# Graph attention on eight cores: four of 33 neighbour masks made on VectorE, the flag test behind the last products, stage orders set anew

**Profiler page.** One profiled execution on the slowest core, in us unless ns is written; L12 is line 12 of the kernel. 1 busy time (PEld: TensorE's weight loads), 2 busy tenths in 40 slices (PEclk: granted clock), 3 DMA queues, 4 the chain that ended last, 5 costly groups with the idle time before them and its releaser, 6 DMA issues.

```text
span 165.6 us, 2336 instructions; the slowest of 8 cores (162.7 to 165.6 us)
## 1 busy us (share of the span) xinstructions
PE 98.7 (60%) x530; PEld 57.8 (35%) x530; DVE 113.7 (69%) x499; ACT 116.4 (70%) x176; POOL 95.6 (58%) x203
## 2 busy tenths in 40 slices
PE   0060661719425497787566647967788697884710
PEld 0000220103213166324232233733357696774600
DVE  6978789889782726885696488797797598650300
ACT  8527624998970698999779997799993676863210
POOL 7970017000676686878878853888687778832210
PEclk9999998555975559759999995799999699999555
DMA  5999889999999999999999999995101010001010
GB/s 145 264 327 312 289 266 364 330 342 368 332 306 335 324 350 331 354 328 337 314 333 338 337 325 314 366 327 197 40 0 41 2 36 17 14 20 29 13 29 28
DMA packets 7800, 37.78 MB, mean 228 GB/s; under 512 B 1681, under 2 KB 2891, under 8 KB 3652
## 3 DMA queue, kind: packets, MB, share of 16 engines
q1 hardware_dynamic: 6456, 35.41, 63.2%
q0 software_dynamic: 1248, 2.12, 5.2%
q10 hardware_dynamic: 76, 0.03, 0.1%
HBM read 37.42 MB, written 0.52 MB: 229 GB/s over the span
## 4 chain that ended last, share of the span: by engine, by line
DMA 48%; DVE 12%; POOL 11%; issue 9%; PE 6%; ACT 6%; SPq 4%; POOLq 0%; DVEq 0%; ACTq 0%
DMA adj_ring<-adj 45%; ACT mask_ring L720 4%; DMA wT<-work 3%; POOL work L634 3%; POOL root L646 3%; SPq L493 2%; DVE work L1005 1%; DVE V L874 1%; DVE bn L993 1%; POOL diag L675 1%; ACT work L743 1%; PE bank L1337 1%; DVE work L1016 1%; PE bank L1326 1%; PE bank L1346 1%
## 5 line engine op out<-in xcount | busy, mean ns | idle before, releaser
L720 ACT ACTIVATE mask_ring<-adj_ring,neg_half 127x2048 bf16<-127x2048 int32 x32 | 63.6, 1997 | 22.1 <-DMA adj_ring<-adj 18.3
L1243 PE MATMUL bank<-mask_ring,pack_w 128*128 128x512 bf16 x128 | 43.4, 477 | 38.0 <-ACT mask_ring L720 28.9
L634 POOL DMA_INDIRECT work<-x,idx x39 | 40.7, 1044 | 25.3 <-DVE idx L987 15.3
L1243 PEld LDWEIGHTS bank<-mask_ring,pack_w 128*128 128x128 bf16 x128 | 12.2, 114 | 60.0 <-ACT mask_ring L720 37.0
L874 DVE MAX8 V<-bank 128x8 f32<-128x64 f32 (+2 forms) x72 | 15.7, 282 | 6.1 <-PE bank L1243 4.9
L743 ACT ACTIVATE work<-work,shift,root 128x128 f32<-128x128 f32 x39 | 16.2, 483 | 1.7 <-POOL shift L648 1.6
L993 DVE BATCH_NORM_STATS2 bn<-work 128x6 f32<-128x128 f32 x39 | 9.4, 281 | 6.5 <-DMA work<-x,idx 5.4
L1316 PE MATMUL bank<-xT,w_z 128*128 128x384 f32 (+2 forms) x26 | 12.2, 555 | 1.0 <-ACT xT L752 1.0
L1326 PE MATMUL bank<-diag,work 127*128 127x127 f32 (+2 forms) x78 | 12.0, 291 | 1.2 <-issue 1.1
L646 POOL TENSOR_TENSOR root<-root,power 128x3 f32<-128x3 f32 (+2 forms) x13 | 12.0, 919 | 1.1
L1326 PEld LDWEIGHTS bank<-diag,work 127*128 127x128 f32 x78 | 10.8, 207 | 2.5 <-issue 2.4
(11 more groups left out here) (166 smaller groups left out, 207.9 us busy)
## 6 DMA issues: line engine op xcount, KB each, us to landing
adj_ring<-adj SPq DMA_DIRECT2D x32, 1024.0 KB
work<-x,idx POOLq DMA_INDIRECT x39, 7.1
x_own<-x_rows SPq DMA_DIRECT2D x1, 576.0 KB, 17.5
out<-x_own SPq DMA_DIRECT2D x7, 63.5 KB
adj_ring<-adj_heavy SPq DMA_DIRECT2D x1, 384.0 KB
adj_ring<-adj_heavy SPq DMA_DIRECT2D x1, 256.0 KB
mask_ring<-cell_no ACTq DMA_DIRECT2D x7, 4.0 KB
w_sb<-w SPq DMA_DIRECT2D x1, 64.0 KB, 16.6
```

Source lines behind the costliest of these rows:

```text
L634: pool.indirect_dma_start(out=G[:, e, :], out_offset=None, in_=x[:, :], in_offset=bass.IndirectOffsetOnAxis(ap=idx[:, e:e + 1], axis=0), b ...
L720: nc.scalar.activation(mask_ring[rows, q % RING, :], adj_ring[rows, q % RING, :], ACT.Sign, bias=neg_half[rows, 0:1]).then_inc(act_mask, 1)
L1243: last = nc.tensor.matmul(packed[h % HALVES][:, :], pack_w[:, second * (PACK // 2) + k, :], mask_ring[:, q % RING, k * BANK:(k + 1) * BANK ...
```

**Timings so far.**

| what | value |
|---|---|
| time, median of 3 runs | 167.8 us (167.76 to 169.49) |
| the profiled execution's own time | 167.36 us |
| its span on the slowest core (core 4) | 165.6 us; the 8 cores 162.7 to 165.6 |
| PE busy | 98.7 us (60%) |
| DVE busy | 113.7 us (69%) |
| ACT busy | 116.4 us (70%) |
| POOL busy | 95.6 us (58%) |
| DMA | 37.78 MB, mean 228 GB/s over the span |
| chain that ended last, by engine | DMA 48%, DVE 12%, POOL 11%, issue 9%, PE 6%, ACT 6%, SPq 4% |
| largest line of that chain | DMA adj_ring<-adj 45% |
| L720, the 32 masks on ACT | 63.6 us busy, 1,997 ns each |

**Computes.**

```python
h = maximum(layernorm(x), 0)                      # (8192, 128)
s = h @ W
e = leaky_relu((s @ a_src)[:, None] + (s @ a_dst)[None, :], 0.2)
valid = (adj > 0) & (s.sum(axis=1) != 0)[None, :]
att = where(valid, softmax(where(valid, e, -1e9), axis=1), 0)
L = valid.sum(axis=1)
attention = where(att >= 1e-4, att, 0) * L[:, None]
attention = where((att.max(axis=1) > 1e-4)[:, None], attention, 0)
out = x + elu(s' + attention @ s')                # in the kernel the product with W comes last
```

**Patch.** Masks 2.1, 4.1, 6.1 and 8.1 are made by VectorE as 0 or 2, in place of ScalarE's -1 or 1. Since these stand 1 higher than before, the weight row of the second quarter of a half (part of `pack_w`) gets a constant and the spare row of the mask slots ones or zeros from `second_row`; slot 0 gets its spare row after the first pack, and six more memsets on GpSimd fill these rows. `sums` on TensorE waits for the attention copy only behind its first matmul. The stage orders of all engines are other ones; of the tables only the ends that matter most are shown.

```diff
+BY_VECTOR = [(t, 1) for t in range(2, NTILE, 2)]
...
 VECTOR_ORDER, the last third:
-                  decode 5, z 7, max 3, keys 16, bounds 5, stats 9, rank 7, inv 2, keep 2, pick 11, z 8, max 4, stats
-                  10, keys 17, decode 6, inv 3, stats 11, bounds 6, rank 8, elu 0, inv 4, pick 12, keep 3, keep 4, elu
-                  1, z 9, room 0, max 5, z 10, max 6, inv 5, stats 12, elu 2, keep 5, z 11, inv 6, keep 6, elu 3, max
-                  7, inv 7, keep 7, elu 4, z 12, max 8, elu 5, inv 8, keep 8, flags 0, elu 6, count 0, elu 7, elu 8"""
+                  pick 10, decode 5, mask 8.1, bounds 5, z 6, max 2, keys 16, rank 7, stats 9, z 7, pick 11, elu 0,
+                  max 3, stats 10, keys 17, decode 6, inv 2, keep 2, stats 11, bounds 6, rank 8, z 8, inv 3, pick 12,
+                  keep 3, max 4, z 9, elu 1, max 5, inv 4, keep 4, room 0, z 10, inv 5, max 6, stats 12, elu 2, keep
+                  5, inv 6, z 11, max 7, keep 6, elu 3, inv 7, keep 7, z 12, max 8, elu 4, inv 8, keep 8, elu 5, elu
+                  6, flags 0, elu 7, count 0, elu 8"""
 SCALAR_ORDER, from mask 7.2 of before and after:
-                  norm 7, not 5, mask 7.3, not 6, mask 8.0, turned 7, norm 8, mask 8.1, turned 8, mask 8.2, att 2, exp
-                  2, mask 8.3, not 7, att 3, norm 9, sums 0, att 4, exp 3, exp 4, turned 9, elu 0, sums 1, norm 10,
+                  7, not 5, not 6, turned 6, mask 8.0, turned 7, att 2, mask 8.2, norm 8, mask 8.3, att 3, exp 2, norm
+                  9, att 4, not 7, exp 3, turned 8, sums 1, norm 10, turned 9, att 5, not 8, turned 10, norm 11, att
...
 TENSOR_ORDER, the last third:
-                  att 4, turn 9, product 0, sums 1, z 9, att 5, bounds 6, turn 10, att 6, lists 12, product 1, sums 2,
-                  att 7, turn 11, z 10, sums 3, product 2, att 8, z 11, product 3, sums 4, att 9, turn 12, att 10,
-                  product 4, sums 5, z 12, product 5, sums 6, att 11, product 6, sums 7, att 12, flag 0, product 7,
-                  sums 8, product 8"""
+                  pack 8.3, att 4, sums 1, z 8, bounds 6, turn 9, att 5, turn 10, lists 12, att 6, z 9, product 1,
+                  turn 11, att 7, sums 2, z 10, sums 3, product 2, att 8, z 11, product 3, att 9, sums 4, turn 12, att
+                  10, z 12, product 4, sums 5, att 11, product 5, sums 6, att 12, product 6, sums 7, product 7, sums
+                  8, flag 0, product 8"""
 POOL_ORDER, the last third:
-                clamp 7, root 9, scale 2, gather 11, root 10, over 6, scale 3, root 11, finish 0, gather 12, finish
-                1, scale 4, scale 5, root 12, finish 2, scale 6, finish 3, scale 7, finish 4, finish 5, scale 8,
-                finish 6, finish 7, finish 8"""
+                clamp 7, over 5, root 9, gather 11, finish 0, root 10, over 6, scale 2, root 11, scale 3, gather 12,
+                scale 4, finish 1, scale 5, root 12, finish 2, scale 6, finish 3, scale 7, finish 4, scale 8, finish
+                5, finish 6, finish 7, finish 8"""
 SYNC_ORDER, behind the loads:
-                4, store 0, store 1, sums 5, sums 6, store 2, sums 7, store 3, store 4, sums 8, store 5, store 6,
-                store 7, store 8"""
+                store 0, sums 4, sums 5, store 1, sums 6, store 2, sums 7, store 3, sums 8, store 4, store 5, store
+                6, store 7, store 8"""
...
         def wait_mask(eng, q):
-            eng.wait_ge(act_mask, q + 1)
+            by_vector = [quarter_no(t, c) for t, c in BY_VECTOR]
+            if q in by_vector:
+                eng.wait_ge(dve_mask, by_vector.index(q) + 1)
+            else:
+                eng.wait_ge(act_mask, q + 1 - sum(m < q for m in by_vector))
...
-            pool.memset(cell_row[:, 3:PACK, :], 0.0).then_inc(row_filled, 1)
+            pool.memset(cell_row[:, 3:PACK // 2, :], 0.0).then_inc(row_filled, 1)
+            pool.memset(cell_row[:, PACK // 2, 0:SPARE], HALF_BITS[PACK // 2] - HALF_BITS[PACK]).then_inc(row_filled, 1)
+            pool.memset(cell_row[:, PACK // 2, SPARE:P], 0.0).then_inc(row_filled, 1)
+            pool.memset(cell_row[:, PACK // 2 + 1:PACK, :], 0.0).then_inc(row_filled, 1)
+            pool.memset(second_row[:, :, BANK:], 0.0).then_inc(row_filled, 1)
+            pool.memset(second_row[:, 0, 0:BANK], 0.0).then_inc(row_filled, 1)
+            pool.memset(second_row[:, 1, 0:BANK], 1.0).then_inc(row_filled, 1)
...
                 act.wait_ge(pack_ready, PACK_CONSTS)
-                for slot in range(1, RING):
+                act.dma_start(mask_ring[SPARE:P, 1, :].rearrange("p (k c) -> p k c", c=BANK), cell_no[0:4, 0:BANK]).then_inc(cells_in, 16)
+                act.wait_ge(row_filled, ROW_CONSTS)
+                act.dma_start(pack_w[SPARE:P, :, :], cell_row[:, :, :]).then_inc(cells_in, 16)
+                by_vector = {quarter_no(t, c) % RING for t, c in BY_VECTOR}
+                for slot in (*range(2, RING), 0):
                     half, second = divmod((slot - 1) % QUARTERS, 2)
-                    numbers = cell_no[2:4, :] if second else cell_no[0:4, half * BANK:(half + 1) * BANK]
-                    last_row = mask_ring[SPARE:P, slot, :].rearrange("p (k c) -> p k c", k=numbers.shape[0])
-                    act.dma_start(last_row, numbers).then_inc(cells_in, 16)
-                    if slot == 1:
-                        act.wait_ge(row_filled, 5)
-                        act.dma_start(pack_w[SPARE:P, :, :], cell_row[:, :, :]).then_inc(cells_in, 16)
+                    if slot == 0:
+                        act.wait_ge(packed_ready, 1)
+                    if second:
+                        act.dma_start(mask_ring[SPARE:P, slot, :], second_row[:, int(slot in by_vector), :]).then_inc(cells_in, 16)
+                    else:
+                        act.dma_start(mask_ring[SPARE:P, slot, :].rearrange("p (k c) -> p k c", c=BANK),
+                                      cell_no[0:4, half * BANK:(half + 1) * BANK]).then_inc(cells_in, 16)
...
+            def make_mask(t, c):          # on VectorE
+                q = quarter_no(t, c)
+                wait_adj(dve, q)
+                rows = slice(0, SPARE)
+                nc.vector.tensor_scalar(mask_ring[rows, q % RING, :], adj_ring[rows, q % RING, :], 0, 2.0, ALU.is_gt, ALU.mult).then_inc(dve_mask, 1)
...
                 if q == 1:
-                    pe.wait_ge(cells_in, 16 * RING)
+                    pe.wait_ge(cells_in, 16 * (RING + 1))
...
             def sums(t):
                 R_t = ROWS[t]
-                pe.wait_ge(att_ready, LAST_CHUNK[t] + 1)
                 if t:
                     pe.wait_ge(accT_ready, t)
+                else:
+                    pe.wait_ge(own_y_ready, 1)
                 nc.tensor.matmul(acc[:, 0:R_t], xn_own[:, t, :], ident[:, 0:R_t], start=True, stop=False)
+                pe.wait_ge(att_ready, LAST_CHUNK[t] + 1)
```

More of the change, by code:

```diff
@@ L111 @@
[L111 to L115, removed]
-                  norm 7, not 5, mask 7.3, not 6, mask 8.0, turned 7, norm 8, mask 8.1, turned 8, mask 8.2, att 2, exp
-                  2, mask 8.3, not 7, att 3, norm 9, sums 0, att 4, exp 3, exp 4, turned 9, elu 0, sums 1, norm 10,
-                  att 5, turned 10, not 8, att 6, elu 1, norm 11, sums 2, att 7, turned 11, exp 5, sums 3, elu 2, exp
-                  6, att 8, elu 3, norm 12, att 9, exp 7, sums 4, turned 12, att 10, elu 4, sums 5, elu 5, exp 8, sums
-                  6, att 11, elu 6, sums 7, att 12, elu 7, sums 8, elu 8"""
@@ L132 @@
-POOL_ORDER = """over 0, own 0, over 1, gather 0, over 2, gather 1, gather 2, root 0, gather 3, clamp 2, root 1, root
-                2, gather 4, root 3, gather 5, over 3, gather 6, clamp 3, clamp 4, root 4, root 5, gather 7, root 6,
-                gather 8, scale 0, over 4, root 7, clamp 5, clamp 6, scale 1, root 8, gather 9, over 5, gather 10,
-                clamp 7, root 9, scale 2, gather 11, root 10, over 6, scale 3, root 11, finish 0, gather 12, finish
-                1, scale 4, scale 5, root 12, finish 2, scale 6, finish 3, scale 7, finish 4, finish 5, scale 8,
-                finish 6, finish 7, finish 8"""
@@ L138 @@
-SYNC_ORDER = """load 1, load 2, load 3, load 4, load 5, load 6, load 7, load 8, sums 0, sums 1, sums 2, sums 3, sums
-                4, store 0, store 1, sums 5, sums 6, store 2, sums 7, store 3, store 4, sums 8, store 5, store 6,
-                store 7, store 8"""
+VECTOR_ORDER = """keys 0, keys 1, decode 0, keys 2, consts 0, own 0, bounds 0, rank 0, mask 2.1, keys 3, decode 1,
+                  pick 0, keys 4, bounds 1, rank 1, keys 5, pick 1, keys 6, pick 2, decode 2, pick 3, keys 7, weights
+                  0, stats 0, mask 4.1, stats 1, weights 1, pick 4, stats 2, keys 8, bounds 2, stats 3, rank 2, keys
+                  9, decode 3, pick 5, z 0, bounds 3, keys 10, stats 4, pick 6, z 1, max 0, keys 11, z 2, inv 0, keep
+                  0, mask 6.1, rank 3, rank 4, stats 5, z 3, pick 7, keys 12, stats 6, z 4, max 1, pick 8, keys 13,
```

(38 more changed lines are left out.)

**Outcome.** Run time went up by 1.1%.

| | before | after |
|---|---|---|
| time, median | 168.1 us (16 runs) | 169.4 us (16 runs) |
| ratio to the kernel before | 1 | 1.011 (95% interval 1.008 to 1.014) |
| the profiled execution's own time | 167.4 us | 169.8 us |
| its span, median of the 8 cores | 163.5 us | 166.1 us |
| from the end of the last finish to the end of the span, median of the cores | 7.2 us | 9.1 us |

The kernel after the change is 1.1% slower by the ratio: 1.8 us, where 4.1 us less were forecast (the two medians are 1.3 us apart). Every ratio here compares runs in the faster of the chip's two states alone, so it is not the quotient of the medians. The first fence shows the page of after, with its busy line, the chain that ended last, and the group of the normalizations on ScalarE.

What follows compares the result with a forecast made beforehand. The adjacency stream bounds the kernel up to about 113 us, then a chain of short steps over all engines. 2.75 and 1.1 us, together 3.9, off 167.8 give 163.9; new orders make it 163.7 us, 8 in 10 between 161.0 and 167.3.

Steps and rivals of the forecast that it cites:

- Product 8 follows the flags: On TensorE at the end: with sums 8 done inside the wait for the flags, product 8 follows them directly, 2.75 us less.
- z 12 directly after the turned tile: On the path that sets the end: last scores, and the transfer of sums and flags, come 1.1 us earlier.
- The masks: Four masks leave ScalarE (8 us); VectorE gets 8.8 us at about 2.2 us each, mostly during the stream; no net gain.
- The startup is covered by eight ring slots: At the start: more rows filled and ScalarE waiting for the first pack cost some us, which eight ring slots cover.
- The new orders may save a few tenths: Stage orders of the engines: a few tenths of a us more, taking the forecast from 163.9 to 163.7 us.
- The rival, VectorE behind near the stream's end: Masks 6.1, 8.1, keep 2, z 8 ahead of pick 12: last lists about 6 us late, 170 us; slower by over 1%: 0.09.

**Why the prediction was wrong.**

The main cause: the last gather on GpSimd started 4.2 us later (134.9 us in place of 130.7), the end of the kernel hangs on it through a line of stores, and the new place of the flag test gave back only 1.8 us of that.

The output leaves in stores of 127 rows, which took 3.0 us each, one after the other. GpSimd finishes tile 2 directly behind its work on the last gather, 8.7 us after that gather's start before the change and 8.8 us after it, and the stores of tiles 2 to 8 then left one behind the other up to the end, with one break before the change and none after it. Before the change the span ended 24.1 us behind the start of tile 2's finish, after it 22.4 us (medians of the cores). So the finish of tile 2 came 4.3 us later, the way from there was 1.8 us shorter, and the span grew by 2.6 us. These distances hold in the other kernels whose 127-row stores went through one queue: 24.1 us in the two that kept the flag test's old place, 22.2 to 22.4 us in the five that had the new one.

With the stores widened to all 128 rows, and nothing else touched, the changed kernel took 167.5 us where the kernel before, with its narrow stores, took 170.5 on the same chip: 2.1% faster (ratio 0.979) in place of 1.1% slower (1.011). The time from the last finish to the end fell from 9.1 to 5.2 us, so the line of stores had cost the changed kernel 3.9 us by the profiles; the two ratios give 5.4 us, and their intervals reach from about 3.7 to 7.1. That is a gain of the stores and not of the change. The kernel before with whole stores was not run; if its 7.2 us fell to 5.2 as well, the two kernels would be level, as their last finishes began at 156.4 and 156.6 us. This is an estimate.

Point by point:

- **Product 8 follows the flags, 2.75 us less.** This is the step that failed: the wait was there and shrank (from 3.12 to 0.53 us between the start of the flags' transpose and product 8), but product 8 and the last finish were not on the path that sets the end, before the change as little as after it. Before, the first packet of the last store left 3.6 us behind the end of the last finish, where a store that did not have to queue needed 0.8 us; so 2.7 us of an earlier product 8 were worth nothing. What the flag test did hold up was tile 6: VectorE waited 3.98 us for the test's input with elu 6 behind it, and the line of stores stood still for 1.2 us. With only the flag test moved behind product 7 and sums 8, and elu 6 ahead of it, the kernel was 1.8% faster (ratio 0.982, 3.1 us, interval 1.8 to 4.4), and the span ended 22.2 us behind the start of tile 2's finish in place of 24.1. That the gain came near 2.75 us is luck: it came by another way.
- **z 12 directly after the turned tile, 1.1 us less.** It did begin 0.06 us after its input and not 1.13, but 3.3 us later than before the change, and in the changed kernel it is not on the path either, since the line of stores starts from tile 2. It took its place from product 4 and sums 5, and on VectorE elu 4 moved behind z 12 and max 8, so tile 4 finished 5.5 us late; even that tile's store still had to wait for the stores ahead of it (its first packet left 2.6 us behind the finish). The profile before had shown the line: a floor of 22 GB/s without a break from 155 us to the end, three stores in 9.5 us. The prediction read the last chain of instructions and never asked how fast the stores drain.
- **The masks: no net gain and no loss.** Wrong in the loss. VectorE needed 1.22 to 1.28 us for one, not 2.2: the estimate came from a copy of a repeated row at 1.07 ns an element, where the mask took 0.60. The Trainium skill, VectorE: DVE Perf Modes, section Mode 2×_2P — use both read ports for one tensor, says that an operation with one tensor source may make two results a cycle if source and result are in SBUF and their outermost dimension is even (or odd and the same in both). The mask, with 2,048 elements a row, fits that, and its rate, 1.8 times the copy's, agrees; the copy too has one source in SBUF, in 39 repeats of a row, and why it ran at the slower rate no run shows. Still the masks cost: with the old orders and masks 4.1, 6.1 and 8.1 on VectorE the kernel was 1.2% slower (ratio 1.012), 2.0 us. Beside the kernel that differs from the one before in the flag test alone, its stages were at most 0.4 us late at 109 to 112 us; then mask 8.1 put 1.15 us between decode 5 and z 7, about its own length, and the last gather came 1.2 us later. ScalarE made mask 8.3 0.8 us earlier there, yet keys 17, which need it, came 1.3 us later, and VectorE had no idle time ahead of them: it was VectorE that was behind. The rest of the 2.0 us is not explained.
- **The startup is covered by eight ring slots.** True for the end: packs began 2.6 us later, since TensorE waited 9.3 us for the spare rows and not 6.8 (two fences below, before and after), but at keys 15, at 109.6 us, before and after are level.
- **The new orders may save a few tenths.** Wrong, and it is most of what made the last gather late. Beside the kernel with the flag test alone moved (each on a chip where the kernel before took 170.1 to 170.6 us), the last gather started 2.0 us later with all the new orders and 3.7 us later with the new orders behind 105 us alone; these two kernels were 0.5% and 1.1% slower than the one before (1.005 and 1.011), the flag test's gain included, and the changed kernel with the old orders behind 105 us was 0.8% slower (1.008). Which entry does it stays open: taking away the plainest hold, 3.6 us of ScalarE's idle time for root 8, brought mask 8.3 2 us forward and left keys 17 where it was, and the ratio of 1.004 beside 1.011 is too little to name it the cause.
- **The rival, VectorE behind near the stream's end, 170 us.** This is the way it went: the last picks came 2.8 us late and the last gather 4.2, not 6. Against that it set gains of 3.9 us, where 1.8 came; that 169.4 us lies so near to 170 is two errors that cancel.

```profile
PE bank L1243 <- DMA mask_ring<-cell_no: 6.8, 1, 6.8
```

```profile
PE bank L1271 <- DMA mask_ring<-work: 9.3, 1, 9.3
```

Why a store takes 3 us is told by the runs as far as this: packets of 512 B came one every 23 to 24 ns, as well with one queue as with the stores split over two, and with 128 rows a store landed in 1.5 us, its packets within about 0.4 us, with slices of up to 146 GB/s. The Trainium skill, DMA: Bandwidth & Descriptors, section Why a DMA increments its semaphore by 16 and not by 1, says that such a transfer runs on the largest number of engines up to 16 that divides the outer sizes of both sides: one for 127 rows, sixteen for 128. The runs agree: 3.0 us of packets in single file against 0.4 us.

**What to carry to other kernels.**

Before pricing a gain at the end of a kernel, look at what lies behind the last instruction: a flat floor of GB/s there (22 here) means stores in a line, and then the end is the finish of the tile at the head of the line plus the stores still to go, and what speeds up only the last tile is worth nothing. Widening the stores from 127 to 128 rows took that line away here, though it stores rows nobody reads. In a kernel whose engines each work off a fixed order, work moved to the engine that is busy at that moment can cost its full length, as mask 8.1 did, and the relief of the other engine counts only if somebody waits for it there.

**What was not expected of the hardware.**

- A store of 127 rows of 512 B took 3.0 us (22 GB/s), one of 128 rows 1.5 us from issue to landing, with slices of up to 146 GB/s. Splitting the 127-row stores over two queues did not raise the rate: 21 packets a microsecond from each.
- SyncE's issue of a 127-row store took between 0.23 and 2.67 us, longest with several stores under way; with whole stores it took 0.33 to 0.40 us.
- VectorE made a mask of 127 x 2048 from int32 to bf16 in 1.22 us in most cases, ScalarE in 2.0 us.
- The costs of parts of an order did not add: beside the kernel before, the new orders behind 105 us alone 1.011, the new orders up to 105 us with the masks on VectorE 1.008, all new orders 1.005, each with the flag test moved, which alone made 0.982.
